# Causal attention by pairs of heads: probabilities times values in four groups of three units, with seven places for probabilities

### What is the reference?

```python
q = (x @ Wq + bq).reshape(Bv, Tv, N_HEAD, HEAD_DIM)        # HEAD_DIM 8
k = (x @ Wk + bk).reshape(Bv, Tv, N_HEAD, LATENT)          # LATENT 64
v = (x @ Wv + bv).reshape(Bv, Tv, N_HEAD, LATENT)
qc = jnp.einsum('bthd,dl->bthl', q, Wc)
att = jnp.einsum('bthl,bshl->bhts', qc, k) * SCALE
causal = jnp.tril(jnp.ones((Tv, Tv), dtype=bool))
att = jnp.where(causal[None, None], att, -jnp.inf)
att = jax.nn.softmax(att, axis=-1)
y = jnp.einsum('bhts,bshl->bthl', att, v).reshape(Bv, Tv, N_HEAD * LATENT)
return y @ Wo + bo
```

### What does the change do?

`weigh` takes three units where it took two, so that a step has four such groups instead of six. `sum_up` and `turn_shift` now stand directly behind the second group of the pair. The first and second scores are laid anew around these groups. The ring of probabilities in SBUF has seven places instead of five and runs on across the pairs; the projection ahead of the attention keeps its `xT` and `z` in the same memory. ScalarE's two reads of the output, and those of the sums and the shifts, take other places in its order.

```diff
-    COUPLES = NU // 2
-    RING = 5
-    turns = list(range(10)) + ["sums"] + list(range(10, 15)) + ["max"] + list(range(15, 2 * NU))
+    TRIPLES = NU // 3
+    RING = 7
+    turns = list(range(18)) + ["sums", "max"] + list(range(18, 2 * NU))
...
+    z_room = prob_room[:, H * VD * GT:H * VD * GT + 4 * GROUP].rearrange("p (s n t) -> p s n t", s=2, n=2)
+    xT_room = prob_room[:, H * VD * GT + 4 * GROUP:H * VD * GT + 6 * GROUP].rearrange("p (s t) -> p s t", s=2)
...
-        return prob[:, (u - FIRST) % RING, h, o:GROUP]
+        return prob[:, (j.c * ADDS + u - FIRST) % RING, h, o:GROUP]
...
-            def weigh(j, couple):
-                exped.wait(pe, j.times(2 * NU, 4 * couple + 3))
-                for u in (2 * couple, 2 * couple + 1):
+            def weigh(j, triple):
+                for u in range(3 * triple, 3 * triple + 3):
                     kt, c = units[u]
+                    exped.wait(pe, j.times(2 * NU, 2 * u + 1))
...
                 first(0)
-                second(0, 3)
+                second(0, 2)
                 first(1)
-                second(3, 4)
+                second(2, 4)
+                first(2)
+                second(4, 6)
+                first(3)
                 if three:
-                    weigh(i - 3, COUPLES - 1)
-                second(4, 5)
-                first(2)
-                second(5, 7)
-                first(3)
-                second(7, 8)
+                    weigh(i - 3, TRIPLES - 1)
                 first(4)
-                if two:
-                    weigh(j, 0)
+                second(6, 8)
                 first(5)
                 second(8, 10)
                 first(6)
-                if three:
-                    sum_up(i - 3)
                 second(10, 12)
                 first(7)
                 if two:
+                    weigh(j, 0)
+                first(8)
+                second(12, 14)
+                first(9)
+                second(14, 16)
+                first(10)
+                second(16, 18)
+                first(11)
+                if two:
                     weigh(j, 1)
-                second(12, 13)
-                first(8)
-                second(13, 15)
-                first(9)
+                if three:
+                    sum_up(i - 3)
                 if there(n, 1):
                     turn_shift(i - 1)
+                first(12)
+                second(18, 19)
+                first(13)
+                second(19, 21)
+                first(14)
+                second(21, 24)
+                first(15)
                 if two:
                     weigh(j, 2)
-                first(10)
-                second(15, 16)
-                first(11)
-                second(16, 18)
-                first(12)
-                second(18, 19)
-                if two:
-                    weigh(j, 3)
-                second(19, 21)
-                first(13)
-                second(21, 22)
-                first(14)
-                if two:
-                    weigh(j, 4)
-                first(15)
-                second(22, 24)
...
-                    if t == 4 and there(n, 3):
+                    if t == 2 and there(n, 3):
+                        pv_mm.wait(act, (i - 3).times(2 * NU, 2 * units.index((GROUP // P - 1, 0)) + 1))
+                        read_output(i - 3, 0, o_read0, n == 3)
+                    if t == 6 and there(n, 3):
                         pv_mm.wait(act, (i - 3).times(2 * NU, 2 * NU - 1))
                         read_output(i - 3, 1, o_read1, n == 3)
-                    if t == 14 and there(n, 1):
+                    if t == 17 and there(n, 3):
...
+                    if t == 17 and there(n, 1):
```

More of the change, by code:

```diff
@@ L894, in _, with project_qkv @@
                 s.sync(sp)
-def project_qkv(nc, S, space, wq, bq, scale, wk, bk, wv, bv, vd, ahead, v_room=None, xn_room=None):
+def project_qkv(nc, S, space, wq, bq, scale, wk, bk, wv, bv, vd, ahead, v_room=None, xn_room=None, xT_room=None, z_room=None):
     ctx, sb, sem, steps = space
@@ L906, in project_qkv @@
     xn = sb("xn", [P, 2, GROUP]) if xn_room is None else xn_room
-    xT = sb("xT", [P, 2, GROUP])
-    z = sb("z", [P, 2, 2, GROUP])
+    xT = sb("xT", [P, 2, GROUP]) if xT_room is None else xT_room
+    z = sb("z", [P, 2, 2, GROUP]) if z_room is None else z_room
     parts = sb("parts", [P, 2, 2, PARTS, GROUP], BF16)
@@ L1735, in step @@
                         elif n != 2:
-                            pv_mm.wait(act, (j - 1).times(2 * NU, 2 * (u + RING) + h))
-                            wait_for_added(act, j - 1, u - FIRST + RING, h)
+                            pv_mm.wait(act, (j - 1).times(2 * NU, 2 * (u + ADDS - RING) + h))
+                            wait_for_added(act, j - 1, u - FIRST + ADDS - RING, h)
                         nc.scalar.activation(weights(j, u, h), ps[:, bank(t, j.c), offset(u):GROUP],
                                              ACT.Exp).then_inc(exped.sem, 1)
-                    if t == 4 and there(n, 3):
+                    if t == 2 and there(n, 3):
+                        pv_mm.wait(act, (i - 3).times(2 * NU, 2 * units.index((GROUP // P - 1, 0)) + 1))
+                        read_output(i - 3, 0, o_read0, n == 3)
+                    if t == 6 and there(n, 3):
                         pv_mm.wait(act, (i - 3).times(2 * NU, 2 * NU - 1))
                         read_output(i - 3, 1, o_read1, n == 3)
-                    if t == 14 and there(n, 1):
+                    if t == 17 and there(n, 3):
+                        h = i - 3
+                        sum_mm.wait(act, h.times(1))
+                        if n != 3:
+                            act.wait_ge(sums_stored, h.times(16 * 2 * CH))
+                        nc.scalar.activation(sums_out[:], ps[:, bank("sums", h.c + 1), :],
+                                             ACT.Copy).then_inc(sum_read.sem, 1)
+                    if t == 17 and there(n, 1):
                         h = i - 1
@@ L1749, in step @@
                                              ACT.Copy).then_inc(m_read.sem, 1)
[L1750 to L1759, removed]
             nc.scalar.activation(S.act_warm[:], S.eps[:], ACT.Exp)
@@ L1869, in attend_pairs @@
     ahead = Shared()
-    return attach, ahead, v_room, o_out
+    return attach, ahead, dict(v_room=v_room, xn_room=o_out, xT_room=xT_room, z_room=z_room)
 def quads_of(S):
@@ L2284, in causal_attention @@
         with space[0]:
-            attach, ahead, v_room, xn_room = attend_pairs(nc, S, space, early)
+            attach, ahead, rooms = attend_pairs(nc, S, space, early)
             project = project_qkv(nc, S, space, S.a1_wq, S.a1_bq, LATENT ** -0.5, S.a1_wk2, S.a1_bk2, S.a1_wv, S.a1_bv,
-                                  LATENT, ahead=ahead, v_room=v_room, xn_room=xn_room)
+                                  LATENT, ahead=ahead, **rooms)
             run_one_by_one(nc, project, attach(project))
```

### What does the profiler show before the change?

The page is one execution under the profiler, slowest core; times in us unless marked ns, Lnnn a source line. Parts: engine busy times, 40 slices in busy tenths (PEclk is TensorE's granted clock), DMA queues, the critical chain, the costliest instruction groups (busy, mean ns, idle before and its releaser), DMA issues. The chain is left out here.

```text
span 3001.6 us, 43570 instructions
## 1 busy us (share of the span) xinstructions
PE 2496.1 (83%) x13254; PEld 1082.2 (36%) x13254; DVE 2302.0 (77%) x4200; ACT 1892.4 (63%) x3760; POOL 1221.8 (41%) x1394
## 2 busy tenths in 40 slices
PE   5897799999999899969999999996835665655666
PEld 4544122222222354424444444375721111111366
DVE  7777788888888467866666666666459999999953
ACT  2213588888888521226666666605649999999764
POOL 2015433433334201528888988912732020200036
PEclk9999899999999999979999999996979899999879
DMA  4002322222233200552222222254221111111123
GB/s 101 1 1 87 88 75 75 75 75 75 75 108 92 77 1 1 194 174 80 83 87 88 87 89 92 81 206 143 78 78 42 43 42 43 42 42 32 37 71 91
DMA packets 193925, 229.11 MB, mean 76 GB/s; under 512 B 55824, under 2 KB 122128, under 8 KB 193248
## 3 DMA queue, kind: packets, MB, share of 16 engines
q1 hardware_dynamic: 158960, 193.15, 20.1%
q0 software_dynamic: 31360, 30.05, 4.1%
q10 hardware_dynamic: 3376, 3.15, 0.4%
HBM read 139.72 MB, written 87.95 MB: 76 GB/s over the span
## 5 line engine op out<-in xcount | busy, mean ns | idle before, releaser
L1350 DVE TENSOR_REDUCE neg_max<-ps 128x1 f32<-128x1024 f32 x512 | 602.1, 1220 | 100.5 <-PE ps L1243 92.3
L1323 ACT ACTIVATE prob<-ps 128x512 f32<-128x512 f32 x1024 | 556.2, 601 | 94.9 <-PE ps L1257 86.3
L2650 DVE TENSOR_REDUCE neg_max<-ps 128x1 f32<-128x1024 f32 x512 | 581.3, 1216 | 13.9 <-PE ps L2444 13.9
L2520 ACT ACTIVATE ps<-ps,neg_max 128x1024 f32<-128x1024 f32 x512 | 557.4, 1090 | 25.5 <-DVE neg_max L2650 24.7
L1530 POOL TENSOR_TENSOR acc<-acc,prob 128x512 f32<-128x512 f32 (+3 forms) x320 | 534.8, 1690 | 65.1 <-PE ps L1624 31.5
L1779 DVE CUSTOM_DVE_ANT_0 ps<-ps,mask_strip 128x512 f32<-128x512 f32 (+7 forms) x512 | 382.6, 777 | 221.4 <-PE ps L1598 221.3
L2444 PE MATMUL ps<-k_stack,q_stack 128*128 128x512 bf16 x1024 | 330.3, 410 | 239.8 <-ACT ps L2520 219.6
L1738 ACT ACTIVATE prob<-ps 128x512 f32<-128x512 f32 (+3 forms) x640 | 270.4, 473 | 209.7 <-PE ps L1612 149.5
L1257 PE MATMUL ps<-q_stack,k_stack 128*128 128x512 bf16 x1024 | 312.7, 387 | 6.1 <-DMA k_low<-k_parts 3.9
L1267 PE MATMUL ps<-prob,v 128*32 128x512 f32 x2048 | 282.1, 623 | 0.9 <-ACT prob L1323 0.7
L2444 PEld LDWEIGHTS ps<-k_stack,q_stack 128*128 128x128 bf16 x1024 | 62.9, 99 | 502.4 <-ACT ps L2520 422.9
(11 more groups left out here) (368 smaller groups left out, 3911.0 us busy)
## 6 DMA issues: line engine op xcount, KB each, us to landing
q_stack<-q_parts SPq DMA_DIRECT2D x576, 48.0 KB
k_stack<-k_parts SPq DMA_DIRECT2D x576, 48.0 KB
o_quads<-o_out SPq DMA_DIRECT2D x64, 256.0 KB
v<-v_wide SPq DMA_DIRECT2D x32, 512.0 KB
o_pairs<-o_out SPq DMA_DIRECT2D x64, 256.0 KB
num<-o_pairs SPq DMA_DIRECT2D x8, 2048.0 KB, 8.3
q_parts<-parts SPq DMA_DIRECT2D x24, 384.0 KB, 2.8
k_parts<-parts SPq DMA_DIRECT2D x24, 384.0 KB, 2.7
```

The source lines that it names most:

```text
L1323: nc.scalar.activation(prob[:, m % RING, :], ps[:, bank(m), :], ACT.Exp).then_inc(exped.sem, 1)
L1350: nc.vector.tensor_reduce(neg_max[:, i.slot(2), m:m + 1], ps[:, first:first + 2, :].rearrange("p b n -> p (b n)"), AX.X, ALU.max, negate=T ...
L2520: nc.scalar.activation(s, s, ACT.Exp, bias=neg_max[:, n % 2, qt:qt + 1], accum_out=sums[:, cols(n * KTS + qt, 1)]).then_inc(summed.sem, 1)
L2650: nc.vector.tensor_reduce(neg_max[:, n % 2, qt:qt + 1], ps[:, first:first + 2, :], AX.XY, ALU.max, negate=True).then_inc(maxed.sem, 1)
```

### How fast was the old version?

| | us |
|---|---|
| median of 3 runs | 2998.91 |
| lowest and highest run | 2997.56, 3001.38 |
| the profiled execution, its time | 3003.59 |
| the profiled execution, its span | 3001.6 |
| PE busy over the span | 2496.1 (83%) |
| DVE busy | 2302.0 (77%) |
| ACT busy | 1892.4 (63%) |
| POOL busy | 1221.8 (41%) |
| first exponential of the causal pairs starts at | 1337.0 |
| last one starts at | 1951.0 |

### What did the forecast say?

TensorE was taken as the bound, at about 19.2 us a pair; 19.2 - 0.85 + 2.8 made about 21.1, discounted to +1.8 us, times 32 +57 us: 3056 us, range 3018 to 3085.

### Faster or slower?

Slower: a run takes 1.5% more time than it did.

| | before | after |
|---|---|---|
| median, all runs of this comparison, us | 3001.04 (8 runs) | 3045.11 (7 runs) |
| span of the profiled execution, us | 3001.6 | 3043.6 |
| first exponential of the pairs starts, us | 1337.0 | 1333.6 |
| last exponential of the pairs starts, us | 1951.0 | 1991.4 |
| period of one pair on TensorE, us | 19.33 | 20.82 |

The ratio is 1.0152, with a 95% interval of 1.0141 to 1.0164: the change costs 44 us. The trace puts it where the change acts. From the first to the last exponential of the pairs it is 614.0 us before and 657.8 after, 43.8 more. The rest nearly cancels, so that the spans differ by 42.0: what comes ahead is 3.4 us shorter, and what comes after the last exponential takes 1052.2 us where it took 1050.6.

A forecast was written before the change was run, and what follows sets the result against it.

The forecast's parts named there:

- TensorE sets the pace where the change acts: In the window of the pairs TensorE is busy for all 100 us, DVE 65, ACT 61, POOL 90.
- Fewer groups save 0.85 us a pair: On TensorE, three changes fewer between bf16 scores and float32 groups, about 0.26 us each, with the transpose perhaps 0.85 us.
- New waits of about 2.8 us a pair: TensorE waits between groups: mostly six second scores share three banks, so the fourth to sixth each need an exponential; 2.8 us.
- four stretches of scores between the groups: Score columns of 2.4, 2.0, 2.25 and 1.95 us end at 3.0, 3.1, 2.6 and 2.7 us.
- The last stretch: Behind the sums, 1.95 us of score columns become 2.7, as ACT first copies sums and shifts.
- An exponential of 512 columns costs ScalarE 0.55 us: ACT's time for one exponential between groups, about 0.55 us; an output read takes 0.59.
- The discount: For slack counted too strictly in the waits, the sum of about 21.1 us a pair was lowered to +1.8 us.
- the likeliest value: Forecast time of the whole changed kernel: 3056 us, from +1.8 us times 32, or +57 us.
- ACT and DVE were both named as dry after a long group: Longer groups leave ACT and DVE dry, given as reason for about 2.8 us of new waiting a pair.
- Seven places free the ring of probabilities in time: In the pairs, the ring of probabilities with seven places is freed in time; no cost was put on it.
- GpSimd keeps up: POOL's 17 us of work a pair stays below the new period.
- The way to the other side: Rival: the waits hide, ACT and DVE drain their banks fast enough, only saved changes remain, 2975 us; faster had chance 0.10.

### Why was the prediction right, and where its terms were off?

The main cause: with longer and fewer groups of float32 products, the scores between them come in denser stretches, and TensorE waits in these for ScalarE's exponentials and VectorE's row maxima, since both engines ran dry during the group. These waits grew from 0.3 to 2.5 us a pair of heads, while the fewer groups saved 0.7 us. TensorE's period for a pair went from 19.33 to 20.82 us, and 32 times the difference are 48 us; from the first to the last exponential of the pairs the trace shows 43.8 of them, and the measured time rose by 44 us, from 3001 to 3045. With exponentials and row maxima both cut short to 128 columns in the new order, which leaves out most of the softmax, the period fell to 18.97 us and the time to 2982.8 us; the same cuts in the old order gave 0.05 us a pair.

- TensorE sets the pace where the change acts. This was right: it was busy for 100 of 100 us before, and the old order with the exponentials and maxima cut short ran at 19.28 us a pair against 19.33.
- Fewer groups save 0.85 us a pair. The mechanism was right and the size a little too large. Groups, sums and transpose went from 9.82 to 9.38 us, and three of the steps of 0.1 us that TensorE makes ahead of a group are gone: 0.7 us.
- New waits of about 2.8 us a pair, from the four stretches of scores between the groups, laid out by hand at 3.0, 3.1, 2.6 and 2.7 us. Measured without the 0.1 us ahead of the group they are 2.99, 2.99, 2.60 and 2.46. This was the term that decided the sign, and it was right in kind. It was mis-sized in two ways: the waits are 2.5 us, and the forecast set the old order's own waits to nothing, though they were 0.3. The net is +2.2 us where 2.8 had been laid out. The last stretch was laid out too long, with 1.95 us of columns instead of some 1.8.
- An exponential of 512 columns costs ScalarE 0.55 us. This was read too high. In the kernel before, four in a row take 2.06 us and one alone 0.60, so that they start 0.49 us apart; three take 1.57 us in the kernel after. For the three wide ones of a stretch that is 1.65 us laid out against 1.57 measured; the rest of the stretch was laid out short by as much, and it came out at 2.99 us for 3.0: that close a hit is luck.
- The discount. From 19.2 us a pair (the trace has 19.33) the terms as laid out made 21.1, +1.9; the prediction took +1.8 "for slack", without a row for it, so 57 us. Measured were +1.49 us and 44 us. The time of 3045 us lies within the range of 3018 to 3085, 11 us under the likeliest value.
- ACT and DVE were both named as dry after a long group, but the prediction laid out ScalarE's work alone. With ScalarE's second read of the output moved behind three more exponentials, its stretch became shorter by 0.31 us and not by the 0.48 that a read takes; with the exponentials alone cut to 128 columns the time stayed at 3030.2 us, and with the row maxima alone cut at 3041.7. In two of the four stretches the row maxima end at nearly the same moment as the second scores that wait for ScalarE (1614.74 and 1614.76 us), in the other two a few tenths of a us earlier, so either chain hides most of what the other costs.
- Seven places free the ring of probabilities in time, and GpSimd keeps up. Right: put alone into the old order, the seven places gave a ratio of 1.0003, and GpSimd waited 2.95 us for TensorE in each period of the changed kernel.

The way to the other side, that ACT and DVE drain their banks fast enough, was tried in effect by cutting the work of both, and it gave 2982.8 us where the prediction had put 2975. Another order of the scores around four groups was not tried, so the runs do not show how much of the 44 us comes from this order and how much any four groups would cost.

### What carries over to other kernels?

Fewer changes between two kinds of products save some tenths of a microsecond each, but the work of one kind that stood between the groups is pushed together, and the engines that feed on it can work ahead only by as many banks as there are. Before such a merge, count in each stretch how many results must be consumed within it (products minus free banks), and lay their durations end to end: here three exponentials (1.57 us) behind a start delay of 0.7 us are over after 2.3 us, and only then come the last 0.65 us of scores, which makes 3.0 us where the columns alone are 2.4. And where two engines feed back into the same stream, test them together: cutting one of two nearly equal chains shows little (0.48 and 0.10 us a pair), cutting both shows 1.85.

### What did the runs show of the hardware?

- An exponential of 512 columns out of PSUM has a record of 0.60 us, but in a row they start 0.48 to 0.49 us apart: three take 1.57 us (kernel after, from 1603.20), four take 2.06 (kernel before, from 1607.61). The Trainium skill, "ScalarE: Activation LUTs", section "Rules for kernel authors", has a budget of about 0.3 us for each instruction whose bias is a pointer operand, and 0.83 ns for each element; an estimate by it is 0.72 us for 512 columns. The exponentials of this kernel are given no such operand, and the trace's 0.60 us decides.
- In the kernel after, the products with a 64-column stationary side run one behind the other although those of the two heads write different halves of the partitions: eight instructions of 512 columns occupy 1.76 us (1610.13 to 1611.89), 0.22 each. Those with 32 columns overlap: eight of 512 occupy 0.89 us (1617.63 to 1618.52), 0.11 each. Which of the differences between the two (width, order, where the sums land) makes this was not tried.
